# Three of the eight output tiles of the last chunk summed inside its slots, one product per y tile

## The diff under test

The three tiles 24, 25, 26 of the last chunk get a PSUM bank each. In slot gs of the last chunk (from its second on) `accumulate(gs - 1)` multiplies the y tile that still lies in `sgi` by its three weight tiles, which `load_wa` brings into `wg`. The last such call stands in tick TAIL + 1. The other five tiles, 27 to 31, run after the last slot; they take their sixteenth y tile from `sgi`, so that the load of `yb`'s second half waits for 15 tiles and is issued at tick TAIL - 1, and they alternate between `p_z` and `p_s0`.

```diff
+ACC = 3
+LAST = OT * (NC - 1)
-TICKS = OLAG + 2 * NC * OT
+TICKS = OLAG + 2 * (NC * OT - ACC)
+def tail_out(t):
+    k = t - TAIL
+    return LAST + min(k, max(ACC + 1, ACC + k // 2))
...
+        acc_banks = (ps[0], p_s1, p_ss)
+        def p_o(no):
+            if LAST <= no < LAST + ACC:
+                return acc_banks[no - LAST]
+            return p_z if no >= LAST and (no - LAST - ACC) % 2 == 0 else p_s0
...
+            def load_wa(m):
+                sp.dma_start(wg[:, m % 2, 0:ACC * P].rearrange("p (o c) -> p o c", o=ACC),
+                             w_o[0:ACC, :, m * P:(m + 1) * P].rearrange("o p c -> p o c")).then_inc(ld_g[m % 2], 16)
...
             def load_o(o, h):
                 w = MT * P // 2
-                sp.dma_start(wo[:, h * w:(h + 1) * w], w_o[o % OT, :, h * w:(h + 1) * w]).then_inc(ld_o[h], 16)
+                i = o % OT if o < LAST else o % OT + ACC
+                sp.dma_start(wo[:, h * w:(h + 1) * w], w_o[i, :, h * w:(h + 1) * w]).then_inc(ld_o[h], 16)
...
             def load_y(co, h):
-                m = MT // 2 * h
-                sp.wait_ge(st_y, 16 * (MT * co + MT // 2 * (h + 1)))
-                sp.dma_start(yb[:, m:m + MT // 2, :], y_d[co, m:m + MT // 2].rearrange("m p t -> p m t")).then_inc(ld_y[h], 16)
+                a, b = MT // 2 * h, MT // 2 * (h + 1)
+                if (co, h) == (NC - 1, 1):
+                    b -= 1
+                sp.wait_ge(st_y, 16 * (MT * co + b))
+                sp.dma_start(yb[:, a:b, :], y_d[co, a:b].rearrange("m p t -> p m t")).then_inc(ld_y[h], 16)
...
+                    if gs - 2 >= XT - MT:
+                        sp.wait_ge(pe_ac, gs - 1 - XT + MT)
                     load_gate(gs)
...
+                if t == XT:
+                    sp.wait_ge(pe_g, XT - MT)
+                    load_wa(0)
+                    load_wa(1)
+                if XT + 1 < t < TAIL and t - XT < MT:
+                    sp.wait_ge(pe_ac, t - XT - 1)
+                    load_wa(t - XT)
...
+                if t == TAIL - 1:
+                    load_y(NC - 1, 1)
+                if t >= TAIL:
+                    if t == TAIL:
+                        load_rest(LAST)
+                    sp.wait_ge(pe_o, 2 * no + 1 + j)
+                    if no + 1 < NC * OT - ACC:
+                        load_o(no + 1, j)
+                    for o in range(tail_out(t), tail_out(t + 1)):
+                        store_out(o)
+                        if o + 1 < NC * OT:
+                            load_rest(o + 1)
...
+            def accumulate(m):
+                pe.wait_ge(ld_g[m % 2], 16 * (XT - MT + m + 2 - m % 2) // 2)
+                pe.wait_ge(dve_y, XT - MT + m + 1)
...
+                for o in range(ACC):
+                    ins = mm(acc_banks[o], wg[:, m % 2, o * P:(o + 1) * P], sgi[:, m % 2, :], start=(m == 0), stop=(m == MT - 1))
+                ins.then_inc(pe_ac, 1)
+            def quarter(i, r):
+                no = i if i < LAST else i + ACC
+                bank = p_o(no)
...
-                    elif no <= OT * (NC - 1):
+                    elif no < LAST:
                         pe.wait_ge(dve_o, no)
+                    elif i == LAST:
+                        pe.wait_ge(dve_dt, XT)
+                        pe.wait_ge(act_nd, XT)
+                    elif i == LAST + 1:
+                        pe.wait_ge(dve_o, LAST)
                     else:
-                        pe.wait_ge(act_sg, XT - MT)
                         pe.wait_ge(dve_o, no - 1)
                 for k in range(MT // 4 * r, MT // 4 * (r + 1)):
-                    ins = mm(bank, wo[:, k * P:(k + 1) * P], yb[:, k, :], start=(k == 0), stop=(k == MT - 1))
+                    y = sgi[:, k % 2, :] if i >= LAST and k == MT - 1 else yb[:, k, :]
+                    ins = mm(bank, wo[:, k * P:(k + 1) * P], y, start=(k == 0), stop=(k == MT - 1))
...
                     sums(gs, 0)
+                    if t > XT + 1:
+                        accumulate(t - XT - 2)
                     sums(gs, 1)
...
                 else:
                     quarter(no, 2 * j)
+                    if t == TAIL + 1:
+                        accumulate(MT - 1)
                     quarter(no, 2 * j + 1)
...
             def rest(no):
-                bank = p_s1 if no >= OT * (NC - 1) and no % 2 else p_s0
-                dve.wait_ge(pe_o, 2 * no + 2)
+                bank = p_o(no)
+                if LAST <= no < LAST + ACC:
+                    dve.wait_ge(pe_ac, MT)
+                else:
+                    dve.wait_ge(pe_o, 2 * (no if no < LAST else no - ACC) + 2)
```

More of the change, by code:

```diff
@@ L256, in build @@
         pe_y, dve_a, dve_ud, dve_y = sem("pe_y"), sem("dve_a"), sem("dve_ud"), sem("dve_y")
-        pe_o, dve_po, dve_o = sem("pe_o"), sem("dve_po"), sem("dve_o")
+        pe_o, pe_ac, dve_po, dve_o = sem("pe_o"), sem("pe_ac"), sem("dve_po"), sem("dve_o")
         block = ctx.enter_context(nc.Block())
@@ L367, in _ @@
                     sp.wait_ge(dve_y, gs)
+                if 1 <= gs < XT:
                     sp.dma_start(y_d[(gs - 1) // MT, (gs - 1) % MT], sgi[:, (gs - 1) % 2, :]).then_inc(st_y, 16)
@@ L459, in _ @@
                     load_y(0, 1)
-                if t >= OLAG:
-                    if j == (1 if t < TAIL else 0):
+                if OLAG <= t < TAIL:
+                    if j == 1:
                         load_rest(no)
[L463 to L470, removed]
+                    sp.wait_ge(pe_o, 2 * no + 1 + j)
+                    load_o(no + 1, j)
+                    if j == 0 and no % OT == OT - 1:
+                        load_y(no // OT + 1, 0)
                     if j == 0 and no % OT == 0 and no > 0:
                         load_y(no // OT, 1)
-                    if t >= TAIL and j == 1:
-                        store_out(no)
+                if t == TAIL - 1:
[3 more added lines that the diff above has]
+                        load_rest(LAST)
+                    sp.wait_ge(pe_o, 2 * no + 1 + j)
+                    if no + 1 < NC * OT - ACC:
+                        load_o(no + 1, j)
+                    for o in range(tail_out(t), tail_out(t + 1)):
+                        store_out(o)
+                        if o + 1 < NC * OT:
+                            load_rest(o + 1)
             sp.wait_ge(st_o, 16 * OT * NC)
@@ L620, in sums @@
                 ins.then_inc(pe_y, 1)
-            def quarter(no, r):
-                bank = p_s1 if no >= OT * (NC - 1) and no % 2 else p_s0
+            def accumulate(m):
+                pe.wait_ge(ld_g[m % 2], 16 * (XT - MT + m + 2 - m % 2) // 2)
+                pe.wait_ge(dve_y, XT - MT + m + 1)
+                if m == 0:
+                    pe.wait_ge(dve_ssn, NC)
+                    pe.wait_ge(dve_conv, (K_CONV - 1) * XT)
+                    pe.wait_ge(act_sg, XT - MT)
+                for o in range(ACC):
[4 more added lines that the diff above has]
+                bank = p_o(no)
                 if r % 2 == 0:
-                    pe.wait_ge(ld_o[r // 2], 16 * (no + 1))
-                    if no % OT == 0:
-                        pe.wait_ge(ld_y[r // 2], 16 * (no // OT + 1))
+                    pe.wait_ge(ld_o[r // 2], 16 * (i + 1))
+                    if i % OT == 0:
+                        pe.wait_ge(ld_y[r // 2], 16 * (i // OT + 1))
                 if r == 0:
@@ L1224, in _ @@
                     rest(no - 1)
-            for no in range(OT * (NC - 1), OT * NC):
+            for no in range(LAST, OT * NC):
                 rest(no)
```

## The computation

```python
# hidden_states 2x1024x1024; D_IN 2048, N 16, R 64
xn = layernorm(x)
proj = xn @ W_in.T;  u, gate = proj[..., :2048], proj[..., 2048:]
u = silu(conv4(u) + conv_b)
ts, B, C = rms(split(u @ W_x.T))            # 64, 16, 16
dt = softplus(ts @ W_dt.T + b_dt)
state = state * exp(dt * A) + (dt * u) * B  # over 1024 steps, 2048 x 16 states
y = (sum_n(state * C) + u * D) * silu(gate)
s = y @ W_out.T                             # 2048 -> 1024
g = silu(ffn(xn))
out = x + s * g
```

## The kernel as it stood

| what | value |
|---|---|
| time, median of 3 runs | 2543.76 us (2543.21 to 2547.82) |
| the profiled execution: its time, its span | 2546.14 us, 2543.9 us |
| PE busy | 2301.1 us (90%) |
| DVE busy | 2098.4 us (82%) |
| ACT busy | 1296.1 us (51%) |
| POOL busy | 2003.9 us (79%) |
| DMA, 2430 to 2544 us: store of `out`, loads of `xo` and `go`, median issue to landing | 2.5, 2.6 and 2.9 us |
| VectorE's gate product and sum of an output tile, 2413.71 to 2415.13 us | 0.70 and 0.70 us |

### Profiler output for the unedited kernel

The page is one execution under the profiler, slowest core; times in us unless marked ns, Lnnn a source line. Parts: engine busy times, 40 slices in busy tenths (PEclk is TensorE's granted clock), DMA queues, the critical chain, the costliest instruction groups (busy, mean ns, idle before and its releaser), DMA issues.

```text
span 2543.9 us, 19717 instructions
## 1 busy us (share of the span) xinstructions
PE 2301.1 (90%) x5404; PEld 982.4 (39%) x5404; DVE 2098.4 (82%) x2547; ACT 1296.1 (51%) x2306; POOL 2003.9 (79%) x869
## 2 busy tenths in 40 slices
PE   7998999999998999999998999999994888888789
PEld 4553444444433343333433333334331333333334
DVE  4433999999997999999998888988889999999901
ACT  4654556666555555555556546554554444544300
POOL 0004899999997899898988998988889999999700
PEclk9998999999998999999999999999997999999999
DMA  4445223333336422233247422332325211211233
GB/s 153 154 145 194 90 81 104 105 100 104 104 114 260 151 95 98 100 120 117 99 129 291 137 95 93 119 121 95 113 78 224 95 65 56 78 64 57 91 133 115
DMA packets 137581, 301.32 MB, mean 118 GB/s; under 512 B 22208, under 2 KB 38848, under 8 KB 133376
## 3 DMA queue, kind: packets, MB, share of 16 engines
q1 hardware_dynamic: 137472, 300.07, 34.8%
HBM read 228.18 MB, written 71.70 MB: 118 GB/s over the span
## 4 chain that ended last, share of the span: by engine, by line
PE 46%; DVE 23%; POOL 18%; issue 7%; ACT 5%; DMA 1%; SPq 0%; DVEq 0%; ACTq 0%; POOLq 0%
PE ps L530 16%; POOL hb L1247 11%; PE ps L604 9%; PE ps L619 8%; DVE hb L1107 8%; DVE da L1107 7%; POOL hb L1259 6%; PE ps L637 6%; DVE ps L1136 3%; ACT da L868 3%; DVE hb L1124 2%; PE da L530 2%; PE ps L606 1%; PE ps L495 1%; PE ps L554 1%
## 5 line engine op out<-in xcount | busy, mean ns | idle before, releaser
L1247 POOL TENSOR_TENSOR hb<-dtu,bb 128x1024 f32<-128x1024 f32 x512 | 1193.4, 2358 | 46.3 <-DVE dtu L1092 46.3
L868 ACT ACTIVATE da<-ndt,aex 128x512 f32<-128x512 f32 x1024 | 682.5, 686 | 857.2 <-DVE hb L1124 596.1
L1259 POOL TENSOR_TENSOR hb<-hb,cb 128x1024 f32<-128x1024 f32 x352 | 828.6, 2357 | 178.5 <-ACT states L875 120.3
L619 PE MATMUL ps<-hb,idt 128*128 128x512 f32 x1024 | 508.4, 632 | 122.7 <-POOL hb L1259 94.5
L637 PE MATMUL ps<-yb,wo 128*128 128x512 f32 x1024 | 474.7, 618 | 59.8 <-DVE xo L1158 49.6
L1107 DVE TENSOR_TENSOR_SCAN hb<-da,hb 128x512 f32<-128x512 f32 x384 | 454.4, 1210 | 42.7 <-ACT da L868 41.6
L1136 DVE TENSOR_TENSOR ps<-ps,hb 128x512 f32<-128x512 f32 x512 | 348.0, 680 | 105.2 <-PE ps L619 97.5
L1107 DVE TENSOR_TENSOR_SCAN hb<-da,states,hb 128x512 f32<-128x512 f32 x320 | 392.2, 1267 | 16.1 <-ACT da L868 15.3
L530 PE MATMUL ps<-xn,wx 128*128 128x512 f32 x768 | 347.2, 605 | 9.3 <-issue 5.2
L619 PEld LDWEIGHTS ps<-hb,idt 128*128 128x128 f32 x1024 | 194.7, 198 | 407.6 <-issue 211.8
L530 PE MATMUL ps<-xn,wg 128*128 128x512 f32 x768 | 343.2, 597 | 3.4 <-DVE yb L1065 2.5
(11 more groups left out here) (127 smaller groups left out, 1724.0 us busy)
## 6 DMA issues: line engine op xcount, KB each, us to landing
wx<-w_in SPq DMA_DIRECT2D x64, 512.0 KB, 3.6
wo<-w_o SPq DMA_DIRECT2D x64, 512.0 KB, 3.4
wg<-w_g SPq DMA_DIRECT2D x48, 512.0 KB, 3.6
u_d<-uo SPq DMA_DIRECT2D x64, 256.0 KB, 2.0
ui<-u_d SPq DMA_DIRECT2D x64, 256.0 KB, 3.2
bb<-bc_d SPq DMA_DIRECT2D x16, 1024.0 KB, 8.6
cb<-bc_d SPq DMA_DIRECT2D x16, 1024.0 KB, 6.6
sgi<-sg_d SPq DMA_DIRECT2D x64, 256.0 KB, 2.8
```

The lines of the kernel that those rows point to most:

```text
L619: ins = mm(p_y, idt[:], hb[:, q, n, :], start=(q == 0 and n == 0), stop=(q == PE_U[c] - 1 and n == U - 1))
L868: f(da[:, n, :], ndt[:, gs % 2, :], ACT.Exp, scale=aex[:, gs % 2, k:k + 1]).then_inc(act_da, 1)
L1247: nc.gpsimd.tensor_tensor(hb[:, q], w, bb[:, q * U:(q + 1) * U, :], ALU.mult).then_inc(pool_b, 1)
L1259: nc.gpsimd.tensor_tensor(hb[:, q], hb[:, q], cb[:, q * U:(q + 1) * U, :], ALU.mult).then_inc(pool_c, 1)
```

## Timing with the edit

Faster: a run takes 1.4% less time than it did.

| | before | after |
|---|---|---|
| time, median of four runs each | 2545.03 us | 2510.56 us (2509.53 to 2511.28) |
| ratio | | 0.9863 (95% interval 0.9846 to 0.988) |
| the profiled execution: span | 2543.9 us | 2509.1 us |
| first `direct` sum of the stretch compared below | 1993.6 us | 1993.3 us |
| end of the last sum over states | 2412.3 us | 2426.9 us |

By the medians the kernel is 34.5 us faster. By the two spans it is 34.8 us: 49.4 us less behind the last slot, 14.6 us more before it.

What follows compares the result with a forecast made beforehand. VectorE and GpSimd were taken to pace the last sixteen slots, TensorE alone the end. From 2543.8 us, 50 us saved at the end and 7 us added in the slots gave 2501 us, range 2490 to 2512.

Steps and rivals of the forecast that it cites:

- the growth of the slots: Fifteen slots before the end: three more products each, 2.6 us at 0.88, were put at 7 us in all, an estimate.
- The end becomes 82 us in place of 131.6: Behind the last slot: 74.8 us of products, 3 us wait and 3.9 us finish make 82 us, 50 us less.
- 8.8 us for the first eight: End part: the first tile's eight products were priced at 8.8 us, the time they took before the change.
- 0.88 us for each of the other 75: End part: price per product, taken from 120 products in 105.7 us before the change.
- Its 74.8 us: End part: forecast time of the 83 products left there, 8.8 + 75 x 0.88 us.
- The third end tile waits about 3 us for its bank: End part: tiles 24 to 27 pass one xo buffer, some 6.5 us each, so the third end tile waits about 3 us.
- The added products hurt in every second slot only: Slots beginning with a wait of up to 4.8 us for VectorE's xo: TensorE then works almost without a gap, so products lengthen them.
- These slots grow by 1 to 2.5 us: Slots beginning with the xo wait: the added products lengthen each by 1 to 2.5 us, seven times.
- the other slots win part back: Slots without the xo wait: they recover part of the growth, leaving 7 us in all.
- The prediction named GpSimd beside VectorE as what sets the pace: Last sixteen slots: VectorE and GpSimd set the pace, busy 410 and 415 of 426 us, TensorE 359.
- The rival that the prediction named: All fifteen slots: added products at half clock (5.3 us), nothing absorbing them, 79 us more, ending at 2573 us; slower given 0.02.

Runs made afterwards that it cites:

- the run with the alternating bank: Kernel after the change, but tiles 25 and 26 summed into one PSUM bank and the freed bank letting the slots' output tiles alternate; 2501.37 us, 0.9829 of before.

## Looking back

### Why the prediction was right, and which term was mis-sized

The main cause of the outcome is that TensorE sets the time behind the last slot, all but one wait of 5.2 us, and the change takes 45 products and two waits out of that part: from the last sum over states to the end the trace shows 131.6 us before and 82.2 us after. That is 49.4 us less, of which the slots give 14.6 back, and the kernel takes 2510.6 us in place of 2545.0.

The prediction gave 2501 us with a range of 2490 to 2512, so the measured time lies 9.6 us above it and 1.4 us inside the upper end. The step that put it there is the growth of the slots, forecast as 7 us and measured as 15, which is 8 of the 9.6 us.

- *The end becomes 82 us in place of 131.6, so 50 us are saved.* Right, in sum: 82.2 us. With the early load of y, the last y tile from its own buffer and the two banks alone, and no tile summed in the slots, this part measured 113.9 us (17.7 less); the three tiles took it on to 82.2 (31.7 less). Of the 17.7 us, 13.2 are the two idle times, and 4.6 are products that ran slower behind those idle times. The prediction kept such delays in its sum: 8.8 us for the first eight, which take 6.9 at full speed, and 0.88 us for each of the other 75, a mean that holds such delays, where 0.858 is the price at full speed. Its 74.8 us should have been 71.2, 3.6 less.
- *The third end tile waits about 3 us for its bank, since four results pass one buffer at 6.5 us each.* Right in kind, too small in size: the durations that the prediction named for one turn add up to 6.8 us, and turns took 6.8 to 7.2 us. The wait was 5.2 us, and the 15 products behind it took 1.6 us more. Together that is 3.8 us too little against the 3.6 too much of the point above, so that the end came out at 82 is in part luck.
- *The added products hurt in every second slot only, where TensorE waits for VectorE's `xo`, and then works without a gap.* Right: the slots without this wait stayed at 27.4 to 27.5 us, those with it went from 28.7 to 30.8 on average. With the added products of these slots cut to 64 of 512 columns, transfers and waits left in, the kernel took 2499.3 us.
- *These slots grow by 1 to 2.5 us, the other slots win part back, in all 7 us.* This is the term that was mis-sized: 15.2 us over seven pairs, 2.2 us a pair, which is inside the 1 to 2.5 given for one slot. What failed is the winning back: nothing was won back. The other slots were paced by VectorE before and are so after; the slack that TensorE has in them shortens nothing, since they can't be shorter than VectorE's own chain, 27.4 us. What a long slot loses, the next one doesn't make up. The prediction named GpSimd beside VectorE as what sets the pace; it was busy 415 of 426 us before the change, but between 1994 and 2412 us no piece of the chain of waits is its work.
- *What the prediction left out* is why these slots were full. It took the wait for `xo` as 4.8 us of lost time and priced the products at 0.88 us throughout. Each such wait also slowed the four products behind it, at a granted clock of 0.50, to between 5.5 and 6.5 us in place of the 3.67 that they take when the wait is filled: 14.7 us in the seven slots together. Before the change it did so too (5.3 to 6.7 us), but most of that fell into TensorE's slack: VectorE then waited for TensorE 1.9 us in these slots together, and 16.7 us after the change. The rival that the prediction named, in which the added products themselves run at half the clock, did not happen: three of them took 2.6 us in every slot. With the wait filled by five products that nobody reads, the granted clock went from 0.94 to 1.00 between 2030 and 2400 us, the long slots from 30.8 to 28.7 us, and the kernel from 2510.6 to 2497.3 us, though it computed 35 products more. So what was given back has two parts that only together overrun the slot: three more products, 2.6 us, and the slow stretch behind the wait, 2.1 us on average. Taking away either one brought back most of it (11.2 us with the products cut short, 13.3 us with the wait filled). Taking the wait itself away in six of the seven slots did about as well (2501.4 us), and those slots came down to VectorE's 28.4 us.

The Trainium skill, in "TensorE: Matmul & The Clock Gate", section "What's actually happening", says that the array's default is half its clock and that activity, not a boost, releases it. The traces here agree: the first four products behind 4.8 us of idle took 5.5 to 6.5 us, and 3.67 us once the idle time was filled with work of no use. The same page of the Trainium skill, in the section "HAM oscillation — how this bites in real kernels", tells of a kernel in which a wait ahead of each batch of products brings the low clock back every time; the seven waits of this kernel, with 5.5 to 6.5 us for the four products behind each, are the same pattern.

What stays open: the filled run also put two of the summed tiles into one bank to have a bank to spare, as the run with the alternating bank did; no run did that alone, but in the filled run the slots without a wait still took 27.5 us. The program puts the added products behind the wait for `xo`, and no run put them ahead of it. In the kernel after, the y tile that they need is ready at 2198.0 us in the slot whose wait ends at 2201.8, 3.8 us before the end of the wait, and five products fitted into the same wait in the filled run; so by an estimate from these rows the three added ones, 2.6 us, fit into it themselves, which would be useful work in place of products that nobody reads. That the 5.2 us wait of the third end tile could be had back with a second result buffer wasn't tried.

### What to carry to other kernels

Before moving work from the tail into slots that "have idle time", find out for each kind of slot where the engine's idle time lies, and where in the program's order the added work stands. Work that stands behind a wait can't use the idle time of that wait; here it made the slot longer, although TensorE was idle 16% of the slots' time before the change. Only work placed ahead of the wait, which doesn't need what is waited for, runs in it, as the five products of the filled run did. Add to such a wait what it does to TensorE's clock: read the duration of the first products behind it against the same products later in the slot. When the wait can't be removed, products of no use in it may be cheaper than leaving it idle. And in the part where one engine alone is left, every product and every wait counts in full, so that part can be summed from durations; take the full-speed duration, and add what each wait left in it costs the products behind it.

### What the runs showed of the hardware

- TensorE's clock fell to its lower level (half, 1.2 of 2.4 GHz) once in each slot that held 4.8 us of idle: granted 0.94 on average between 2030 and 2400 us after, 0.99 with the wait gone in six of the seven slots, 1.00 with it filled.
- The clock falls inside the idle time and is still low when the products start: in the last long slot of the kernel after it was 0.50 from 2373 to 2378 us, with products from 2376.1 us on, and 1.00 from 2380 us. The first four took 5.1 to 6.7 us in all runs that kept the wait idle, and 3.67 us in each slot in which it was filled. After an idle time of 5.2 us in the end part, 15 products took 14.6 us in place of 13.0.
- Three products cut from 512 to 64 columns with their weight loads kept took 0.78 us in TensorE's timeline, against 2.74 us at full size: an eighth of the columns took more than a quarter of the time.
